# Count blocks of a graph layer in PSUM units of at most three groups: nine units a tile in place of eight

### Which function is being tuned?

```python
def gnn(h, W_self, W_neigh, bias, src, dst):          # 3 layers
    deg = segment_sum(ones, dst)
    inv_deg = where(deg > 0, 1 / maximum(deg, 1), 0)[:, None]
    for l in range(3):
        agg = segment_sum(h[src], dst) * inv_deg
        h = h @ W_self[l] + agg @ W_neigh[l] + bias[l]
        if l < 2:
            h = relu(h)
    return h

x = layernorm(x + gnn(x, ...))
W = zeros((256, 256)).at[src, dst].set(edge_weight)   # indices past 255 are dropped
x = layernorm(x + x @ W)
```

### What was edited?

The 25 groups of a tile are cut into units of 3, 2, 2, 3, 3, 3, 3, 3, 3 groups in place of 4, 3, 3, 3, 3, 3, 3, 3. The first chunk of 7 groups holds three units, the others two as before, so the places of the first chunk are compared in three instructions in place of two, and a new function counts the units of the chunks up to one, where that was twice the chunk. With nine units a tile the bank of a given unit changes from tile to tile. All work on elements stays the same in amount.

```diff
-BANKS = (4, 3, 3, 3, 3, 3, 3, 3)
+BANKS = (3, 2, 2, 3, 3, 3, 3, 3, 3)
 BANK_STARTS = [sum(BANKS[:u]) for u in range(len(BANKS))]
 NB = len(BANKS)
...
+def units_by(w):
+
+    d, c = divmod(w, NC)
+    return NB * d + sum(k < STARTS[c] + CHUNKS[c] for k in BANK_STARTS) if w >= 0 else 0
...
-                after(dve, summed, 2 * (w - 1))
+                after(dve, summed, units_by(w - 2))
                 v.tensor_tensor(hot[:, w % 2, 0:128 * n].rearrange("p (v n) -> p v n", n=n), ramp[:, :, 0:n],
                                 key_src[:, first:first + n].unsqueeze(1).broadcast_to([128, 128, n]), ALU.is_equal)
-                for k in range(2 * c, 2 * c + 2):
+                for k in range(units_by(c - 1), units_by(c)):
                     m, at = BANKS[k], BANK_STARTS[k] - STARTS[c]
```

### What does the profiler show before the change?

How to read it: one execution, slowest core, us unless ns; L and a number is a source line. 1 busy time by engine, 2 the same in 40 slices (tenths; PEclk the granted TensorE clock), 3 DMA queues, 4 the chain that set the end, 5 groups by cost and what they waited for, 6 DMA issues and landing times.

```text
span 622.7 us, 9540 instructions
## 1 busy us (share of the span) xinstructions
PE 586.7 (94%) x3305; PEld 363.1 (58%) x3305; DVE 417.8 (67%) x1050; ACT 224.3 (36%) x582; POOL 358.2 (58%) x351
## 2 busy tenths in 40 slices
PE   5999999999999999999879999999999999999981
PEld 4766666666666668645434555568555555555540
DVE  3789988777777738768666546564357667766673
ACT  2546656565554534123213311024133233331110
POOL 4376677676767600278877776500577777765100
PEclk9999999999999999999989999999999999999995
DMA  5831233332323203432333333214344445443210
GB/s 162 262 117 17 68 97 111 85 95 77 94 83 98 84 8 119 160 94 85 93 87 96 100 100 101 68 32 180 117 118 137 136 134 152 128 134 100 76 33 22
DMA packets 28559, 63.21 MB, mean 102 GB/s; under 512 B 6671, under 2 KB 15626, under 8 KB 28506
## 3 DMA queue, kind: packets, MB, share of 16 engines
q0 software_dynamic: 15648, 40.78, 23.2%
q1 hardware_dynamic: 12570, 21.51, 10.6%
q10 hardware_dynamic: 288, 0.25, 0.2%
HBM read 49.49 MB, written 13.03 MB: 100 GB/s over the span
## 4 chain that ended last, share of the span: by engine, by line
PE 75%; issue 7%; POOL 5%; DVE 5%; DMA 4%; ACT 2%; POOLq 0%; SPq 0%
PE agg L680 41%; PE own L646 9%; PE agg L565 5%; POOL ring L500 5%; PE own L565 4%; PE turn L598 4%; PE agg L662 3%; PE mix L598 3%; PE turn L611 2%; DMA ring<-rows,rows_of 2%; PE turn L619 1%; PE mix L619 1%; ACT range_junk L868 1%; DMA features<-xt 1%; DMA counts<-pairs,counts 1%
## 5 line engine op out<-in xcount | busy, mean ns | idle before, releaser
L500 POOL DMA_INDIRECT ring<-rows,rows_of x300 | 316.4, 1055 | 192.5 <-issue 84.5
L680 PE MATMUL agg<-messages,counts 125*128 125x512 f16 x1500 | 403.0, 381 | 1.0 <-DVE messages L1000 0.9
L680 PEld LDWEIGHTS agg<-messages,counts 125*128 125x128 f16 x1500 | 141.3, 98 | 138.6 <-issue 10.6
L856 ACT ACTIVATE features<-turn,bias_t 128x125 f32<-128x125 f32 x100 | 31.1, 363 | 136.0 <-PE turn L611 136.0
L646 PE MATMUL own<-ws,features 128*125 128x256 f32 x300 | 79.5, 387 | 0.0
L1101 DVE TENSOR_TENSOR hot<-early 128x896 f16<-128x896 f16 (+1 forms) x80 | 53.6, 670 | 31.5 <-PE mix L598 30.8
L598 PE MATMUL turn<-hot 128*128 128x125 f16 x260 | 65.3, 259 | 3.6 <-DVE hot L1106 2.4
L1135 DVE TENSOR_REDUCE h<-agg 125x256 f32<-125x512 f32 x50 | 34.6, 691 | 50.0 <-PE agg L680 43.7
L646 PEld LDWEIGHTS own<-ws,features 128*125 128x125 f32 x300 | 55.5, 189 | 14.7 <-issue 3.5
L1106 DVE TENSOR_TENSOR hot<-early 128x375 f16<-128x375 f16 (+1 forms) x160 | 61.5, 427 | 0.0
L598 PE MATMUL mix<-hot 128*128 128x125 f16 x240 | 58.4, 249 | 0.0
(11 more groups left out here) (155 smaller groups left out, 539.3 us busy)
## 6 DMA issues: line engine op xcount, KB each, us to landing
ring<-rows,rows_of POOLq DMA_INDIRECT x300
rows<-messages SPq DMA_DIRECT2D x6, 768.0 KB, 4.1
out<-hot SPq DMA_DIRECT2D x25, 125.0 KB
hot<-x SPq DMA_DIRECT2D x16, 125.0 KB
features<-xt SPq DMA_DIRECT2D x5, 384.0 KB, 3.4
rows<-messages SPq DMA_DIRECT2D x3, 640.0 KB, 2.9
rows<-messages SPq DMA_DIRECT2D x3, 512.0 KB, 2.7
rows<-messages SPq DMA_DIRECT2D x3, 384.0 KB, 2.3
```

Of the source, the lines that this page charges most:

```text
L500: nc.gpsimd.indirect_dma_start(out=ring[:, n % RING, :], out_offset=None, in_=rows, in_offset=bass.IndirectOffsetOnAxis(ap=rows_of[:, ROUN ...
L680: ins = nc.tensor.matmul(agg_of(layer, pos)[:, :], counts[:, d, NP * of:NP * of + 128], messages[:, of, :], start=(q == 0), stop=(q == NT ...
L856: ins = nc.scalar.activation(halves(features_of(ORDERS[layer][pos]))[:, k, 0:NP], turn[0][:, k * NP:(k + 1) * NP], ACT.Relu, bias=bias_t[: ...
```

### How fast was the old version?

| | |
|---|---|
| median of 3 runs | 623.65 us (621.54 to 625.54) |
| profiled execution | 624.51 us, span 622.7 us |
| TensorE matmul busy | 586.7 us, 94% |
| VectorE busy | 417.8 us, 67% |
| ScalarE busy | 224.3 us, 36% |
| GpSimd busy (gathers) | 358.2 us, 58% |
| 200 to 220 us (layer 0): PE, VectorE, ScalarE busy | 20.00, 13.72, 9.44 us |
| TensorE waiting for L840's copies, whole span | 0.9 us, 3 times |

### What did the forecast say?

The tensor engine, in order and busy nearly throughout layer 0, was taken as the bound. About 7 us lost on 13 tiles, against 1.2 us saved on six, was netted as about 5.5 us more: 629.0 us, between 623.5 and 634.5.

### What happened to the run time?

New time over old: 1.0056, so slower.

The kernel after takes 627.72 us (median of 8 runs, 626.49 to 628.90), the kernel before 623.86 us over 8 runs: ratio 1.0056, 95% interval 1.0031 to 1.0080. The change costs 0.56%. The profiled execution took 626.58 us, its span 624.7 us; before, 624.51 and 622.7 us.

A forecast was written before the change was run, and what follows sets the result against it.

The forecast's parts named there:

- Steps get shorter: Layer 0 matmuls: smaller stride in places operand saves 0.1 to 0.2 us a tile, 2 to 4 us over 19 tiles.
- One more copy and one more compare: Layer 0: ScalarE has room for another copy, 0.43 us for 250 columns, and VectorE for one more compare.
- The wait behind the range sums: Layer 0, step-2 matmul: waits for unit 1's copy behind ScalarE's range sums; the wait ends 0.75 us later.
- How many tiles lose it: Layer 0: 13 tiles with range sums lose about 7 us; added rounds and own products hide much on some five.
- The net of it: Layer 0 losses and savings together: about 5.5 us more time.
- six tiles without range sums: Layer 0: six tiles where ScalarE does no range sums save 1.2 us.
- The other side: Layer 0: stall mostly hidden at tile boundaries, two-group units give full stride saving, ending at 620 us; no separate chance given.

### Why was the prediction right?

The measured time is 627.72 us; 629.0 us had been predicted, within 623.5 to 634.5, and slower as forecast. The main cause of the loss is the one that was named: on the tiles on which ScalarE also does range sums, the copy of a two-group unit comes behind these sums, and TensorE, which writes the same PSUM bank again two groups later, stands for it. In the trace the count matmul then starts up to 1.53 us after the aggregate matmul ahead of it, where 0.22 us is the rule, and TensorE's stalls ahead of count matmuls in layer 0 sum to 9.7 us against 2.9 us before. With the range sums cut to four elements a row in both kernels, the loss of 0.56% was gone, with 0.2% in favour of the change (ratios 0.9962 after and 0.9982 before, against the unaltered kernel before).

Point by point:

- *Steps get shorter.* The prediction read 0.34 us for a step with four groups to a block of places and 0.31 us with three, took the stride of the moving operand for the cause, and gave two groups as much again: 0.1 to 0.2 us a tile. Measured: 0.28 us with two groups, so 0.22 us a tile (4 steps at 0.335 and 3 at 0.305 us become 3 at 0.305 and 4 at 0.28 us), a little over its upper end. It counted 19 tiles; the trace has 18 whose first seven groups are built in layer 0, 4.0 us in all. With the blocks of places made smaller and the PSUM units left alone the kernel took 621.56 us, ratio 0.9966: the cause is the layout in SBUF, in which the stride and the places where the blocks start changed together. The Trainium skill, SBUF — State Buffer, section Door 1: The DMA port swizzle, gives 16-byte lines, with full bandwidth from two accesses to a line on, and a free stride of 8 bf16 elements. This case's traces differ: f16 strides of 4, 6 and 8 bytes (four, 2.7 and two elements to a line) have steps of 0.28, 0.305 and 0.335 us, and the measurement decides.
- *One more copy and one more compare.* Estimated at 0.43 us for the 250-column copy; measured 0.40 us. Neither shows a cost of its own: with short range sums in both kernels they are still there, and the loss is gone (621.87 against 622.94 us).
- *The wait behind the range sums.* The prediction put its end 0.75 us later on a tile. On a tile without key copies or added rounds the time from the copy of the unit ahead of the first seven groups to the waiting matmul went from 2.67 us (64.03 to 66.70) to 3.40 us (63.80 to 67.20), 0.73 us later. On the tile at 126 us it was only 0.40 us later (3.32 to 3.72 us): there key copies had already put off the range sums of the kernel before, from 0.39 us after the start of that copy (64.03 to 64.42) to 1.02 us (123.99 to 125.01).
- *How many tiles lose it.* This is the mis-sized term. The prediction wrote 7 us of loss on 13 tiles, with much of the wait hidden on some five of them. Take on each tile the time from the first count matmul of the first seven groups to the first one behind them. After the change it is 3.37 to 3.42 us on nine of the tiles with range sums, as the wait sets it, whether TensorE has added rounds between or not; before, it was 2.65 to 2.72 us on four of these and 2.86 to 2.98 us on five. On three more the product of a gathered tile falls into this stretch; TensorE's own work fills it, 3.64 us before and 3.42 us after (the matmul at 108.18 follows the aggregate matmul at 107.96 without a stall). So four tiles lost about 0.7 us each, five lost 0.4 to 0.55 us, three gained 0.22 us and the thirteenth lost nothing to speak of: 4.5 us together, not 7. The stalls themselves grew by 6.8 us, but that is another quantity, as TensorE spends the shorter steps ahead of a stall waiting; that it is near 7 us is chance.
- *The net of it.* The prediction took 1.2 us off for six tiles without range sums; there are five, with 1.1 us. Its terms, 7 less 1.2 us, give 5.8 us, where it wrote 5.5 us. Measured: 4.5 less 1.1 us is 3.4 us by these distances; 3.2 us within layer 0 by the reductions' starts; 3.9 us in the medians.
- *The other side* (steps saved, stalls hidden, 620 us) is where the parts go that avoid the stall: the stride alone 621.56 us, and units of 3, 4 and then threes 622.19 us.

The units alone, with the wide places of before, took 630.42 us (ratio 1.0099); the stride alone has ratio 0.9966; their product is 1.0065. The change is a gain of a third of a per cent and a loss of one per cent, made together. That the loss needs the short unit, and not only another order of the copies, is shown by units of 3 and 4 groups: the same order, and 0.31% faster than before. The Trainium skill, Perfetto Trace Analysis, section Optimization Strategy, says that the same gap repeated on the engine that should be saturated can mean that there is not enough SBUF or PSUM for the next tile, by the count of buffers or the size of tiles. The trace agrees as to the size: 11 waits for the copy, up to 1.1 us each, and with a unit of four groups in that place 2 waits, 0.3 us in all.

What stays open: at the reduction of the first tile of layer 0, ahead of the first range sum, the kernels are already up to 0.8 us earlier or 1.2 us later than the kernel before. That was not followed up, and it may be part of why sums by stage and medians differ by about 1 us.

### What carries over to other kernels?

With two buffers, the copy of a unit must be done when the unit after next begins. So before making units smaller, look in the trace for the longest other work of the copying engine and for the unit whose copy falls behind it: from where that work begins to where the waiting unit begins, there must be time for the work and the copy. Here 1.6 us of range sums and 0.4 us of copy stood against four steps of 0.28 us, 1.1 us. With units of 3 and 4 groups 1.6 and 0.6 us stood against seven steps, about 2.3 us, and hardly a wait was left. Making the compute unit and the layout of its operand separate choices gives the gain without the loss (621.56 us with the smaller blocks of places alone). When a wait is priced, time saved ahead of it is not saved: write the wait's end on the clock of the engine that ends it, and count each saving once: with the smaller blocks alone the stalls grew from 2.9 to 4.4 us, and 2.1 of the 3.7 us saved within the stage were left.

### What did the runs show that was not expected?

- A compare on VectorE hardly gets shorter from 375 to 250 elements: 385 ns for 250 (blocks of two), 414 ns for 375 (blocks of three), 510 ns for 500 (blocks of four).
- A range sum of 8 elements a partition takes 297 ns and 191 ns more to read the accumulator, where 512 elements take 718 and 191 ns: cutting its work by 64 left 0.71 us of the pair's 1.6 us on ScalarE.
- The share of busy time does not show stalls of this kind when they are short: in the kernel before, PE is listed with 0.9 us of waits for the copies, while the distances of the starts have 2.0 us of it (five tiles, 0.3 to 0.6 us each), since the modelled ends of matmuls cover the first part of each.
